# GCN layer and low-rank feed-forward: the graph tables from ranks in the sorted edge list, in chunks of 125 edges, in place of a histogram over all tiles

## The chip, the cores and the metric

One core of a Trainium2 chip runs the whole program. The metric is device time in microseconds (us), lower is better: the median of three runs of the kernel before is 1387.94 us.

## The reference, cut to what matters

```python
# x: 10000 x 1024 f32; src, dst: 12500 int32, sorted by dst (stable): 2500 random entries, and one self loop of each node
def gnn(x, src0, dst0, W, b):                  # n = 10000
    src, dst = concat(src0, arange(n)), concat(dst0, arange(n))   # a second self loop of each node
    deg  = segment_sum(1, dst, n)
    dinv = rsqrt(deg)
    h = x @ W
    return relu(segment_sum(h[src] * (dinv[src] * dinv[dst])[:, None], dst, n) + b)
def ffn(x, U1, V1, b1, U2, V2, b2):            # 1024 -> 256 -> 64, gelu, 64 -> 256 -> 1024
    return gelu(x @ U1 @ V1 + b1) @ U2 @ V2 + b2
x = x + gnn(layernorm(x), src, dst, W, b)
x = x + ffn(layernorm(x), ...)
```

In the drawn list an extra entry of a node stands ahead of the node's own loop, as the loops were appended before the stable sort.

## The kernel before, in words

**Main part.** The 10000 nodes lie in 79 tiles of 128 nodes. For a tile the kernel loads its own rows of x, gathers up to 64 rows of neighbours by an indirect DMA with the index table `nb_src`, gathers their degree factors with `nb_didx`, normalises both (`coefs`, `neighbour_rows`), adds the neighbours to their nodes by a product with a one-hot matrix made from `nb_row` (`neighbours`, `mix`), transposes (`turn_y`), splits into a high and a low part (`high_part`, `low_part`) and multiplies by W, split into `w_hi` and `w_lo`, in 48 matmuls per tile (`product`, L1038). Bias, ReLU, second norm and the feed-forward product follow. All engines run the same software pipeline over tiles: `steps` calls a `step` per tile, which does parts of up to five tiles in an order written out by hand; the tile loop is not touched by the diff, but for waits on the parts of W at tile 0.

**Before the tile loop** the tables must exist: `nb_src`, `nb_didx`, `nb_row` (for each of 64 slots of each tile: which row, whose factor, which node), `dinv` (factor of each node), and the flag `over_i`, which sends all engines to a second copy of the main part, `main(True)`, that treats edges one column at a time (`general`), where a tile has more neighbours than slots. The 12500 edges lie as 125 partitions by 100 columns (EP by EC). VectorE makes `in_tile` (L646: for each edge, 79 tiles wide, is it in the tile), 125x7900 elements. TensorE counts what lies in partitions above (L934), VectorE scans (L662), masks (L664) and folds 79 tiles to one rank per edge (L669, 7 steps). Then in 20 groups of 5 columns VectorE makes one-hots of the slot and the node (L680, L692; in late groups also of loops, L688), GpSimd multiplies the slot one-hots by two digits (L336), ScalarE makes loop one-hots for the early groups (L503, L508), and TensorE adds up degrees (L969), loops (L971) and slots (L981), 15 matmuls per group. VectorE decodes the sums (L713 to L728), raises `tables_ready`, takes the flag (L732, L733), computes the inverse root of the degrees (`inverse_root`, L611 to L623, L736 to L740), and loads the flag into a register and branches to `main(False)`. Its next instruction is the first `bn_stats` (L769).

**Other work before the loop.** SyncE loads the edges, the factors U1, U2, V1, V2 and the eight blocks of W, in this order; ScalarE rounds W to `w_hi` (L471), GpSimd takes `w_lo` (L326). TensorE transposes U1 (L926), and multiplies out U1 V1 (L941) and U2 V2 (L947); ScalarE copies these (L485, L487) and the row of b2 (L491); VectorE takes their low parts (L708, L743). GpSimd clears buffers, issues the first gathers (L369) and, when `dinv` has gone to memory (L282), the gathers of factors (L376). ScalarE clears three row buffers (L514).

**Queues.** Each engine runs its instructions in the order written. SyncE's own queue holds the plain DMAs, and a wait in it holds all later loads.

Of the kernel before, what the change touches and what calls it, by code (L numbers as in the profile page):

```python
# [17 lines left out]
def gcn_ffn(nc, x, src, dst, W, b, U1, V1, b1, U2, V2, b2, out):  # L18
    F32, F32R, F16, I32 = mybir.dt.float32, mybir.dt.float32r, mybir.dt.float16, mybir.dt.int32
    ALU = mybir.AluOpType  # L20
# [3 lines left out]
    P = 128  # L24
# [6 lines left out]
    EP = max(p for p in range(1, P + 1) if E % p == 0)  # L31
    EC = E // EP
# [4 lines left out]
    WB = 4  # L37
# [6 lines left out]
    GROUP = 5  # L44
    RING = 4
    TURNS = EC // (RING * GROUP)
    LATE = TURNS * 7 // 10
    assert EC == TURNS * RING * GROUP and 2 <= LATE < TURNS and GROUP * NT <= H2 and N <= 7 * 2048 and D == 1024 and FF <= 64 and H2 == 512

    ctx = ExitStack()  # L50
    with ctx:  # L51
# [3 lines left out]
        def sem(name):  # L55
# [25 lines left out]

        not_first = shared[:, 0:4 * D].bitcast(F16)[0:EP, 0:NT * EC]
        count = shared[:, 4 * D:8 * D].bitcast(F16)[0:EP, 0:NT * EC]
        count3 = count.rearrange("p (t c) -> p t c", c=EC)
        u1T = shared[:, 8 * D:10 * D].rearrange("p (r n) -> p r n", r=RC)
        v2_t = shared[:, 10 * D:12 * D].rearrange("p (r n) -> p r n", r=RC)
        w_stage = shared[:, 12 * D:16 * D].rearrange("p (k n) -> p k n", k=WB)
        hots = shared[:, 8 * D:12 * D].bitcast(F16)
        node_hot = hots[:, 0:RING * GROUP * P].rearrange("p (b g n) -> p b g n", b=RING, g=GROUP)
        slot_hot = hots[:, 3 * D:3 * D + RING * GROUP * SLOTS].rearrange("p (b g n) -> p b g n", b=RING, g=GROUP)  # L90
        slot_val = hots[:, 5 * D:5 * D + 2 * RING * GROUP * SLOTS].rearrange("p (b g v n) -> p b g v n", b=RING, g=GROUP, v=2)
        u1_t = shared[:, 12 * D:14 * D].rearrange("p (k r) -> p k r", k=KC)
        b2_t = shared[:, 18 * D:19 * D]

        (tq, empty, deg, dinv_a, dinv_y, dinv2, loops1, nb_from, nb_lo, nb_hi, code_i) = (
            shared[:, 14 * D + i * NT:14 * D + (i + 1) * NT] for i in range(11))
        nb_from, nb_lo, nb_hi, code_i = (a.bitcast(I32) for a in (nb_from, nb_lo, nb_hi, code_i))
        SMALL = 16 * D + 14 * EC
# [154 lines left out]
        def _(sp):  # L253
# [10 lines left out]
            for k in range(KC):  # L264
                if k == 2:
                    sp.wait_ge(u1T_ps, 1)
                if k >= WB:
                    sp.wait_ge(w_lo_ready, k - WB + 1)
# [879 lines left out]
```

## Time and profile before

| what | value |
|---|---|
| median of 3 runs | 1387.94 us (1387.36 to 1388.12) |
| profiled execution, span from first to last instruction | 1385.5 us |
| median less that span (no own time of the profiled execution stands in the profile) | 2.4 us |
| busy: PE / DVE / ACT / POOL | 93% / 82% / 52% / 62% of the span |
| first matmul of the main product (L1038) | 148.07 us after the start of the span |
| mean granted TensorE clock | 0.949 |

How to read it: PE is TensorE's matmuls, PEld its weight loads, DVE VectorE, ACT ScalarE, POOL GpSimd, SP SyncE; a "q" behind the name is that engine's sequencer. A timeline row gives the start, the time from the first start to the last end of a merged group, the engine, the line, the operation, output<-input with its shape, how many, and in brackets the idle time before it and what ended that. L12 is line 12 of the kernel before. A granted clock of 1.00 is 2.4 GHz, 0.50 is 1.2 GHz.

### The profile page before, as it was taken

Reading aid. Unit: us, or ns where it says so; the run is one execution under the profiler, and the core shown is the slowest. Engines: PE = TensorE matmul, PEld = TensorE weight load, DVE = VectorE, ACT = ScalarE, POOL = GpSimd, SP = SyncE. Lnnn points to the kernel's source line nnn. Section 1 sums busy time; section 2 is a strip of 40 time slices with the busy share of each in tenths; the row PEclk is TensorE's granted clock in tenths of the full one; section 3 lists DMA queues with packets and bytes.
Section 4 is the critical chain, followed back from the end, with each engine's and each line's share of the span. In section 5 each row is a group of like instructions: output and inputs, shape, how many; then the busy total and the mean of one; then the engine's idle time right before and its main releaser. Section 6 shows DMA issues by size and latency. Waiting matters only on the chain. (4 is left out here: it accounts for less than half of the span.)

```text
span 1385.5 us, 22485 instructions
## 1 busy us (share of the span) xinstructions
PE 1283.3 (93%) x6707; PEld 1076.2 (78%) x6707; DVE 1138.8 (82%) x2815; ACT 726.7 (52%) x960; POOL 852.5 (62%) x625
## 2 busy tenths in 40 slices
PE   4083899999999999999999999999999999999995
PEld 3062688888888888888888888888888888888884
DVE  8997778888888888888888888888888888888863
ACT  2701365555555555655555555555555555555542
POOL 8895466656665666566556655665666566656542
PEclk9555799999999999999999999999999999999996
DMA  5011122222222212222222232222222222222100
GB/s 189 6 56 42 41 76 78 94 73 91 73 101 76 93 75 98 74 91 75 99 76 88 77 103 74 90 78 96 75 93 74 101 78 90 80 96 85 57 31 32
DMA packets 39996, 110.01 MB, mean 79 GB/s; under 512 B 12462, under 2 KB 13550, under 8 KB 39960
## 3 DMA queue, kind: packets, MB, share of 16 engines
q1 hardware_dynamic: 26056, 89.03, 17.7%
q0 software_dynamic: 13904, 20.55, 4.9%
q8 instruction: 17, 0.28, 0.1%
q14 instruction: 19, 0.16, 0.0%
HBM read 89.47 MB, written 41.00 MB: 94 GB/s over the span
## 5 line engine op out<-in xcount | busy, mean ns | idle before, releaser
L1038 PE MATMUL ps_z<-w_lo,yt_hi 128*128 128x512 f32 x1264 | 510.0, 403 | 0.0
L1038 PE MATMUL ps_z<-w_hi,yt_hi 128*128 128x512 f32 x1264 | 503.1, 398 | 0.8 <-DVE yt_lo L852 0.7
L1038 PE MATMUL ps_z<-w_hi,yt_lo 128*128 128x512 f32 x1264 | 496.1, 393 | 0.0
L387 POOL TENSOR_TENSOR gn_r<-shared,in_tile 128x1024 fp32r<-128x1024 f32 x79 | 190.8, 2415 | 349.2 <-issue 274.6
L1038 PEld LDWEIGHTS ps_z<-w_hi,yt_hi 128*128 128x128 f32 x1264 | 237.8, 188 | 54.8 <-DVE yt_lo L852 1.4
L1038 PEld LDWEIGHTS ps_z<-w_hi,yt_lo 128*128 128x128 f32 x1264 | 238.5, 189 | 46.1
L1038 PEld LDWEIGHTS ps_z<-w_lo,yt_hi 128*128 128x128 f32 x1264 | 238.6, 189 | 41.9
L394 POOL TENSOR_TENSOR xt_r<-shared,xt_r 128x1024 fp32r<-128x1024 f32 x79 | 191.4, 2423 | 111.6 <-ACT shared L555 111.6
L831 DVE TENSOR_TENSOR shared<-ps_z,shared 128x512 f32<-128x512 f32 x158 | 109.3, 692 | 131.8 <-PE ps_z L1038 131.8
L402 POOL TENSOR_TENSOR shared<-shared 128x1024 f32<-128x1024 f32 x79 | 190.6, 2413 | 5.5 <-ACT shared L540 5.5
L546 ACT ACTIVATE shared<-shared,f_bi,f_sc 128x1024 f32<-128x1024 f32 x79 | 98.3, 1245 | 117.1 <-DVE f_bi L792 117.1
L562 ACT COPY h_sum<-ps_q 128x128 f32<-128x128 f32 x79 | 21.0, 266 | 192.2 <-PE ps_q L1069 192.2
L778 DVE BATCH_NORM_STATS2 ln_st<-shared 128x6 f32<-128x512 f32 x158 | 101.6, 685 | 16.6 <-POOL shared L402 14.4
L540 ACT ACTIVATE shared<-shared 128x1024 f32<-128x1024 f32 x79 | 84.0, 1063 | 54.3 <-DVE shared L831 54.3
L535 ACT CAST yt_hi<-ps_t 128x1024 fp32r<-128x1024 f32 x79 | 80.4, 1017 | 60.7 <-PE ps_t L1047 60.7
L521 ACT CAST in_tile<-shared 64x1024 fp32r<-64x1024 f32 x79 | 82.5, 1045 | 43.7 <-DVE shared L807 43.7
L769 DVE BATCH_NORM_STATS2 ln_st<-shared 128x6 f32<-128x512 f32 x158 | 100.8, 680 | 5.2 <-issue 5.2
L859 DVE TENSOR_TENSOR shared<-ps_q,shared 128x1024 f32<-128x1024 f32 x79 | 96.0, 1215 | 8.4 <-PE ps_q L1085 8.4
L846 DVE SCALAR_TENSOR_TENSOR shared<-ps_a,dinv,shared 128x1024 f32<-128x1024 f32 x79 | 100.9, 1277 | 1.5
L554 ACT CAST xt_r<-ps_t 128x1024 fp32r<-128x1024 f32 x79 | 80.4, 1017 | 38.8 <-PE ps_t L1058 38.7
L772 DVE BATCH_NORM_STATS2 ln_st<-shared 128x6 f32<-128x512 f32 x158 | 100.2, 676 | 0.0
L528 ACT ACTIVATE shared<-shared,x_bi,x_sc 128x1024 f32<-128x1024 f32 x79 | 98.4, 1246 | 2.1
(156 smaller groups left out, 2047.6 us busy)
## 6 DMA issues: line engine op xcount, KB each, us to landing
shared<-in_x SPq DMA_DIRECT2D x78, 512.0 KB, 3.3
out<-shared SPq DMA_DIRECT2D x78, 512.0 KB, 2.6
shared<-in_L_gnn_W SPq DMA_DIRECT2D x8, 512.0 KB, 3.3
shared<-in_x,idx_src POOLq DMA_INDIRECT x79, 4.3
g_dinv<-dinv_dram,idx_dinv POOLq DMA_INDIRECT x79, 3.1
shared<-in_L_ffn_U SPq DMA_DIRECT2D x1, 1024.0 KB, 5.7
shared<-in_L_ffn_V SPq DMA_DIRECT2D x1, 1024.0 KB, 7.3
shared<-in_L_gnn_b SPq DMA_DIRECT2D x1, 512.0 KB, 6.7
```

The source lines that it names most:

```text
L387: pool.tensor_tensor(gn_r[:, :], gn_t, gn_hi_t.bitcast(F32), ALU.subtract).then_inc(gn_lo, 1)
L394: pool.tensor_tensor(xt_r[:, :, 1, :], xt_t.rearrange("p (k n) -> p k n", k=KC), xt_r[:, :, 0, :].bitcast(F32), ALU.subtract).then_inc(xT_ ...
L402: pool.tensor_tensor(x1_t[:, j, :], z_t, x_t[:, j, :], ALU.add).then_inc(x1_ready, 1)
L528: act.activation(xs_t, x_t[:, j, :], ACT.Identity, bias=x_bi[:, j, :], scale=x_sc[:, j, :]).then_inc(xs_ready, 1)
L546: act.activation(x1n_t, x1_t[:, j, :], ACT.Identity, bias=f_bi[:, j, :], scale=f_sc[:, j, :]).then_inc(x1n_ready, 1)
L769: dve.bn_stats(ln_st[:, 1, h, :], x_t[:, aj, h * H2:(h + 1) * H2])
L772: ins = dve.bn_stats(ln_st[:, 2, h, :], g_t[:, aj, h * H2:(h + 1) * H2])
L778: ins = dve.bn_stats(ln_st[:, 0, h, :], x1_t[:, fj, h * H2:(h + 1) * H2])
L831: dve.tensor_tensor(z_t[:, cols], ps_z[:, cols], b_all[:, cols], ALU.add).then_inc(z_biased, 1)
L846: dve.scalar_tensor_tensor(y_t, ps_a[:, :], dinv[:, bass.ds(t, 1)], xs_t, ALU.mult, ALU.add).then_inc(y_ready, 1)
L859: dve.tensor_tensor(x1_t[:, j, :], ps_q[:, :], x1_t[:, j, :], ALU.add).then_inc(out_ready, 1)
L1038: mm = pe.matmul(ps_z[:, h * H2:(h + 1) * H2], y_part, w_part, start=(k == 0 and part == 0), stop=last)
```

## The change

The edges now lie as 100 chunks (CH, partitions) of 125 consecutive edges (CL, free). Chunk c is taken to touch only the 4 tiles (WIN) from FIRST[c] on. The rank of an edge in its tile is arithmetic: an edge's position, less the node's number within the tile, less the position where the tile begins (a running maximum along the free axis by one scan of 125 elements, and across chunks by one 100-column matmul, `carry`). Four per-edge rows and the rank are turned by TensorE. VectorE makes window digits (125x400, three times) and slot one-hots (125x6400 in 5 pieces, sources in PSUM and SBUF), and TensorE adds slots by 100 matmuls of 12 columns. One matmul with `fold` spreads the 64 slots to 128 partitions. Degrees come from the slot table: row one-hots (128x5120 in 4 pieces) and 40 matmuls of 2 columns; every node is taken to have one loop in the list, besides the added one. Anything that does not fit (order, window, rank, count of loops) raises the flag. DVE does the last two blocks of `w_lo`; W's first four blocks are loaded amid the factors; U1 V1 and U2 V2 now stand behind the table work in TensorE's queue; x tiles 2 and 3 are loaded later; DVE's low part of U1 V1 and its branch stand behind ScalarE's copies (`uv_ready` 4). The overflow path also changes.

On VectorE the scan of 125x7900, the fold over tiles, the loop of one-hots and the decoding of digits go. The diff, cut to its core, by engine:

```diff
-    EP = max(p for p in range(1, P + 1) if E % p == 0)
-    EC = E // EP
+    CL = max(p for p in range(1, P + 1) if E % p == 0)
+    CH = E // CL
+    CN = N // CH
+    WIN = 4
+    FIRST = [min(max((CN * c + CN // 2 + P // 2) // P - WIN // 2, 0), NT - WIN) for c in range(CH)]
+    PIECES = 5
+    SHARE = CH // PIECES
+    HT = (NT + 1) // 2
+    DPIECES = 4
+    DSHARE = HT // DPIECES
...
@@ SyncE @@
+            sp.dma_start(dst_x[1:CH - 1, 0:CL + 2], bass.AP(dst.tensor, dst.offset + CL - 1, [[CL, CH - 2], [1, CL + 2]])).then_inc(dst_in, 16)
...
+            for k in range(2):
+                load_w(k)
             sp.dma_start(u1_t, U1.rearrange("(k p) r -> p k r", p=P)).then_inc(u_in, 16)
             sp.dma_start(u2_t[0:FF, :], U2).then_inc(u_in, 16)
+            for k in range(2, 4):
+                load_w(k)
...
-            sp.wait_ge(most_ready, 1)
-            for t in range(B):
+            sp.wait_ge(slots_ps, 1)
+            for t in range(2):
                 load(0, t)
-            sp.wait_ge(hot_used, EC // GROUP)
-            sp.wait_ge(slot_used, EC // GROUP)
             sp.wait_ge(dinv_ready, 1)
             sp.dma_start(dinv_dram.rearrange("(p t) o -> p (t o)", p=P), dinv[:, :]).then_inc(dinv_out, 16)
+            sp.wait_ge(uv2_ps, 1)
             sp.dma_start(b_all, b.rearrange("(o n) -> o n", o=1).broadcast_to([P, D])).then_inc(b_all_in, 16)
+            sp.wait_ge(uv_ready, 4)
+            load(0, 2)
+            sp.wait_ge(uv_part, 2)
+            load(0, 3)
...
@@ GpSimd @@
+            for k in range(4):
+                split_low(k)
+            pool.wait_ge(slots_ps, 1)
             pool.memset(in_tile[:, 0:2 * D].bitcast(F32), 0.0).then_inc(g_zero, 1)
             pool.wait_ge(tables_ready, 1)
...
             gather_rows(0, 0)
+            for k in range(4, KC - 2):
+                split_low(k)
             pool.wait_ge(g_rest_zero, 1)
             gather_rows(0, 1)
...
@@ ScalarE @@
+            for k in range(5):
+                split_w(k)
             act.wait_ge(u1T_ps, 1)
             act.copy(u1T[:, 0, :], ps_t[:, :]).then_inc(u1T_sb, 1)
             act.copy(u1T[:, 1, :], ps_q[:, :]).then_inc(u1T_sb, 1)
...
+            for k in range(5, KC):
                 split_w(k)
+            act.wait_ge(g_zero, 2)
+            act.wait_ge(deg_ps, 1)
+            act.copy(shared[:, D:B * D], g_dinv[:, 0:1].to_broadcast([P, (B - 1) * D])).then_inc(g_rest_zero, 1)
             act.wait_ge(uv1_ps, 1)
...
@@ VectorE @@
+            chain(dve.tensor_tensor_scan(begin[:, 0:CL], starts[:, 0:CL], starts[:, 0:CL], 0.0, ALU.max, ALU.max))
+            dve.tensor_scalar(diag[:, 0:CH], ident[e, 0:CH], begin[:, CL - 1:CL], None, ALU.mult).then_inc(diag_ready, 1)
...
+            dve.wait_ge(carry_ps, 1)
+            chain(dve.tensor_reduce(carry[e, :], ps_a[0:CH, H2:H2 + CH], AX.X, ALU.max))
+            dve.scalar_tensor_tensor(neg_rank[:, 0:CL], begin[:, 0:CL], carry[e, :], quota[:, 0:CL], ALU.max,
+                                     ALU.subtract).then_inc(rank_ready, 1)
...
+            for d in range(3):
+                ins = dve.tensor_tensor(digits[:, :, :, d], by_edge[:, 1 + d, :, None].to_broadcast([CL, CH, WIN]), in_window, ALU.mult)
+            ins.then_inc(digits_ready, 1)
+            dve.wait_ge(rank_turned, 1)
+            for q in range(PIECES):
+                cols = slice(q * SHARE, (q + 1) * SHARE)
+                dve.tensor_tensor(slot_hot[f, cols, :], by_rank[:, cols, None].to_broadcast([CL, SHARE, SLOTS]),
+                                  iota_neg[f, None, :].to_broadcast([CL, SHARE, SLOTS]), ALU.is_equal).then_inc(slot_ready, 1)
...
+            dve.scalar_tensor_tensor(nb_didx[:, :], table[:, :, 1], float(NT), table[:, :, 0], ALU.mult,
+                                     ALU.add).then_inc(tables_ready, 1)
+            for q in range(DPIECES):
+                cols = slice(q * DSHARE, (q + 1) * DSHARE)
+                dve.tensor_tensor(row_hot[:, cols, :], iota_16[:, None, :].to_broadcast([P, DSHARE, P]),
+                                  slot_row[:, cols, None].to_broadcast([P, DSHARE, P]), ALU.is_equal).then_inc(row_ready, 1)
...
+            dve.wait_ge(deg_ps, 1)
...
+            norms(2.0).then_inc(dinv_ready, 1)
+
+            dve.wait_ge(w_hi_ready, KC)
+            for k in range(KC - 2, KC):
+                dve.tensor_tensor(w_lo[:, k, :], w_stage[:, k % WB, :], w_hi[:, k, :].bitcast(F32),
+                                  ALU.subtract).then_inc(w_lo_top, 1)
             dve.wait_ge(uv_ready, 4)
             dve.tensor_tensor(uv1[:, :, 1, :], ps_t[:, 0:KC * FF].rearrange("p (k f) -> p k f", k=KC),
                               uv1[:, :, 0, :].bitcast(F32), ALU.subtract).then_inc(uv_part, 1)
...
@@ TensorE @@
+            for c in range(CH):
+                if c % SHARE == 0:
+                    pe.wait_ge(slot_ready, c // SHARE + 1)
+                mm = pe.matmul(ps_z[0:SLOTS, 3 * FIRST[c]:3 * (FIRST[c] + WIN)], slot_hot[0:CL, c, :],
+                               digits[:, c].rearrange("p w d -> p (w d)"), start=False, stop=(c == CH - 1), skip_group_check=True)
+            mm.then_inc(slots_ps, 1)
+            pe.wait_ge(slots_sb, 1)
+            pe.wait_ge(fold_ready, 4)
+            pe.matmul(ps_z[:, H2:H2 + 3 * NT], fold[0:SLOTS, :], slots_t[0:SLOTS, :], start=True, stop=True).then_inc(table_ps, 1)
+            pe.wait_ge(faults_ready, 1)
+            pe.matmul(ps_a[0:1, H2 + 128:H2 + 130], ones[0:CH, :], faults[0:CH, 0:2], start=True, stop=True).then_inc(faults_ps, 1)
+
             pe.wait_ge(u_in, 64)
...
+            for t in range(HT):
+                if t % DSHARE == 0:
+                    pe.wait_ge(row_ready, t // DSHARE + 1)
+                mm = pe.matmul(ps_z[:, H2 + 256 + 2 * t:H2 + 256 + 2 * t + 2], row_hot[:, t, :], halves[:, :], start=True, stop=True)
+            mm.then_inc(deg_ps, 1)
             pe.wait_ge(u1T_sb, 2)
...
+                    if isinstance(m, int) and t == 0 and h == part == 0:
+                        pe.wait_ge(w_lo_ready, min(k + 1, KC - 2))
+                        wait(pe, w_lo_top, k + 3 - KC)
```

## Rows read from the trace of the kernel before

**Rows 1.** The page's parts 1 and 2: TensorE's busy time, and its clock in 40 slices.

```profile
PE 1283.3 (93%) x6707; PEld 1076.2 (78%) x6707; DVE 1138.8 (82%) x2815; ACT 726.7 (52%) x960; POOL 852.5 (62%) x625
...
PEclk9555799999999999999999999999999999999996
```

**Rows 2.** Busy time by window: the window's length, then each engine's busy us.

```profile
200.00:400.00 200.00, 200.00 (x1044) 169.60 (x1043) 167.65 (x445) 112.85 (x143) 123.23 (x91) 1.00 0.24 85
```

**Rows 3.** Waits of TensorE from 148 us on: total, times, longest.

```profile
PE ps_z L1038 <- DVE yt_lo L852: 0.7, 1, 0.7
```

**Rows 4.** Timeline of VectorE, 0 to 115 us: how the tables are made.

```profile
3.63 0.26 DVE L628 TENSOR_SCALAR shared<-shared 125x100 int32<-125x100 int32 x1 [3.63 <-DMA src_i<-in_src]
...
12.25 8.39 DVE L646 TENSOR_TENSOR in_tile<-iota_t,shared 125x7900 f16<-125x7900 f16 x1
20.55 2.40 DVE L648 SCALAR_TENSOR_TENSOR shared<-shared 125x100 f32<-125x100 f32 x1
...
32.42 16.62 DVE L662 TENSOR_TENSOR_SCAN shared<-shared 125x7900 f16<-125x7900 f16 x1
...
55.33 11.45 DVE L669 TENSOR_TENSOR shared<-shared 125x3900 f16<-125x3900 f16 x7
...
67.74 0.82 DVE L692 TENSOR_TENSOR shared<-iota,shared 125x640 f16<-125x640 f16 x1
...
113.17 1.34 DVE L692 TENSOR_TENSOR shared<-iota,shared 125x640 f16<-125x640 f16 x1
```

**Rows 5.** Timeline of all engines, 119 to 149 us: from the tables to the product.

```profile
119.94 0.18 DVE L618 TENSOR_SCALAR shared<-shared 128x79 int32<-128x79 int32 x1
...
121.19 1.22 POOL L369 DMA_INDIRECT shared<-in_x,idx_src  x1 [0.58 <-POOL idx_dinv L360]
...
122.50 0.33 SPq L282 DMA_DIRECT2D dinv_dram<-dinv  x1
...
122.91 0.28 DVE L740 SCALAR_TENSOR_TENSOR own_bi<-shared 128x79 f32<-128x79 f32 x1
...
123.22 1.22 DVE L743 TENSOR_TENSOR uv_b<-shared,uv_b 1x1024 fp32r<-1x1024 f32 x1
126.28 1.00 POOL L376 DMA_INDIRECT g_dinv<-dinv_dram,idx_dinv  x1 [2.35 <-DMA dinv_dram<-dinv]
...
129.62 1.29 DVE L769 BATCH_NORM_STATS2 ln_st<-shared 128x6 f32<-128x512 f32 x2 [5.17 <-issue]
...
136.89 2.35 POOL L387 TENSOR_TENSOR gn_r<-shared,in_tile 128x1024 fp32r<-128x1024 f32 x1 [4.07 <-ACT in_tile L521]
...
148.07 0.79 PE L1038 MATMUL ps_z<-w_hi,yt_hi 128*128 128x512 f32 x1 [0.73 <-DVE yt_lo L852]
```

**Rows 6.** Timeline of GpSimd, 13 to 32 us: four low parts of W.

```profile
13.04 18.73 POOL L326 TENSOR_TENSOR w_lo<-shared,w_hi 128x1024 fp32r<-128x1024 f32 x4 [0.36 <-ACT w_hi L471]
```

**Rows 7.** The page's costliest groups: busy us, mean ns of one, idle before.

```profile
L387 POOL TENSOR_TENSOR gn_r<-shared,in_tile 128x1024 fp32r<-128x1024 f32 x79 | 190.8, 2415 | 349.2 <-issue 274.6
...
L831 DVE TENSOR_TENSOR shared<-ps_z,shared 128x512 f32<-128x512 f32 x158 | 109.3, 692 | 131.8 <-PE ps_z L1038 131.8
...
L859 DVE TENSOR_TENSOR shared<-ps_q,shared 128x1024 f32<-128x1024 f32 x79 | 96.0, 1215 | 8.4 <-PE ps_q L1085 8.4
```

**Rows 8.** Timeline of TensorE, 10 to 71 us.

```profile
10.72 1.94 PE L926 MATMUL ps_t<-ident,shared 128*128 128x128 f32 x8 [10.72 <-DMA shared<-in_L_ffn_V]
...
26.32 3.69 PE L941 MATMUL ps_t<-shared 128*128 128x64 f32 x32
29.85 3.65 PE L947 MATMUL ps_q<-shared 128*128 128x512 f32 x8
...
70.12 0.91 PE L981 MATMUL ps_a<-in_tile,shared 125*128 125x79 f16 x5 [0.36 <-POOL shared L336]
```

**Rows 9.** Timeline of ScalarE, 33 to 37 us.

```profile
33.54 1.01 ACT L487 CAST uv_a<-ps_q 128x1024 fp32r<-128x1024 f32 x1 [2.90 <-PE ps_q L947]
34.57 2.10 ACT L491 CAST uv_b<-shared 1x1024 fp32r<-1x1024 f32 x2
```

More of the change, by code:

```diff
@@ L89, in gcn_ffn @@
[L89 to L96, printed above, removed]
@@ new lines, in gcn_ffn @@
+        edge = [shared[0:CH, D + i * P:D + i * P + P] for i in range(16)]
+        dst_x, tile_x, low_i, hi_i, lo_i = (a.bitcast(I32) for a in edge[0:5])
+        dst_i, next_i = dst_x[:, 1:CL + 1], dst_x[:, 2:CL + 2]
+        is_loop, is_last, own, starts, begin, quota, hi_f, lo_f, neg_rank, wrong, diag = edge[5:16]
+        row_hot = shared[:, D:4 * D].bitcast(F16)[:, 0:HT * P].rearrange("p (t n) -> p t n", n=P)
+        in_window = shared[:, 4 * D:5 * D].bitcast(F16)[0:CL, 0:CH * WIN].rearrange("p (c w) -> p c w", w=WIN)
@@ L470, in split_w @@
                 act.wait_ge(w_in[k], 16)
-                act.copy(w_hi[:, k, :], w_stage[:, (k + 2) % WB, :]).then_inc(w_hi_ready, 1)
-            for k in range(2):
+                act.copy(w_hi[:, k, :], w_stage[:, k % WB, :]).then_inc(w_hi_ready, 1)
+            for k in range(5):
                 split_w(k)
@@ L696, in one_hots @@
-            def one_hots(q, late):
-                for r in range(RING):
-                    slot_rows(q * RING + r, r)
-                    hot_rows(q * RING + r, r, late)
-            one_hots(0, False)
-            for start, end in ((1, LATE), (LATE, TURNS)):
-                with dve.Fori(start, end) as q:
-                    one_hots(q, start == LATE)
+            dve.wait_ge(consts, 7)
+            dve.tensor_scalar(tile_x[:, 0:CL + 1], dst_x[:, 0:CL + 1], 7, None, ALU.arith_shift_right)
@@ L976, in slots @@
-            def slots(g, r):
-                pe.wait_ge(slot_val_ready, g * 2 + 2)
-                for k in range(GROUP):
-                    c = g * GROUP + k
-                    mm = pe.matmul(ps_a[:, H2:H2 + NT], slot_val[0:EP, r, k], in_tile3[0:EP, :, bass.ds(c, 1)],
-                                   start=is_at(c, 0), stop=is_at(c, EC - 1))
-                mm.then_inc(slot_used, 1)
-            def both(q, late):
-                for r in range(RING):
-                    degrees(q * RING + r, r, late)
-                    slots(q * RING + r, r)
@@ L990, in _ @@
-            turns(both)
-            pe.wait_ge(uv_part, 1)
-            pe.wait_ge(most_ready, 1)
-            pe.transpose(ps_t[0:1, 2 * P:3 * P], most[:, :], ident[:, :]).then_inc(most_ps, 1)
-            pe.wait_ge(tq_ready, 1)
-            for bank, digit in enumerate((ident[:, 0:SLOTS], ident[:, SLOTS:P])):
-                for half in range(2):
-                    mm = pe.matmul(ps_t[half * SLOTS:(half + 1) * SLOTS, bank * H2:bank * H2 + NT], digit, tq[:, :],
-                                   start=True, stop=True)
```

495 lines of the change are left out of this document (234 added, 261 removed).

## The prediction

> **What bounds the kernel now.** The page first: TensorE is busy 93% of the span, and its clock digits show the low level (0.5) only in slices 2 to 4, from 35 to 138 us, with a mixed slice behind them and one at the end [rows 1]. The windows then say what kind of bound that is: from 200 to 400 us TensorE is busy 200.00 of 200 us, while VectorE has 167.65 and GpSimd 123.23 [rows 2]. The list of waits from 148 us on holds one wait of 0.7 us before the product [rows 3] and nothing else until the tail. So the program is two parts: a prologue up to the first matmul of the product at 148.07 us [rows 5], and 1385.5 - 148.07 = 1237.4 us of an unbroken TensorE queue. The diff leaves the second part as it is. What counts is the one instant at which that first matmul can start; each us there is a us of the total.
>
> The prologue's timelines show who sets that instant. VectorE hardly rests from 3.63 to 114 us: the tile compare of 8.39 us, the scan of 16.62, the seven fold steps of 11.45, then the groups of one-hots from 67.74 to 114.5 [rows 4]. The tables and the norms follow up to 123.2; then a low part (1.22 us), a gap of 5.17 us with no releaser, which is the load of the flag and the branch, and the first norm statistics at 129.62; from there a fixed chain of VectorE, ScalarE, GpSimd and TensorE steps takes 148.07 - 129.62 = 18.45 us to the first matmul [rows 5].
>
> **The change, part by part.** Removed: all of VectorE's table work with 7900 or more elements per partition and the 20 groups, with their partners on GpSimd, ScalarE and TensorE. Added is a new chain, which I lay out from zero.
>
> (1) Start, 4.7 us. Before, VectorE began at 3.63, when the source indices had come [rows 4]; they are now the fourth DMA instead of the second, with 0.4 us or so (0.33 for the issue of `dinv` [rows 5]) for each, and GpSimd's short constants come first too. I take 4.7, bounds 4 and 7.
>
> (2) Per-edge arithmetic on 125 columns. The twelve chained operations from L618 to L740 take 123.19 - 119.94 = 3.25 us for 79 columns, 0.27 each [rows 5]. There are 23 up to `edge_ready`, some ten of them chained; the others I take at half. 10 x 0.27 + 13 x 0.14 = 4.5. The scan shrinks to 125/7900 of its 16.62 us [rows 4], 0.26. To 9.2 us; all 23 at 0.27 would be 6.2 us, the upper bound. Carry, rank, window test and the turns on TensorE: about six steps of 0.27, 1.5 us. To 10.7.
>
> (3) Digits, three operations and the window test, 400 elements each. The nearest rows have a PSUM source as here: 1215 ns for 1024, 692 for 512, so 1.02 ns for a further element and 0.17 fixed [rows 7]. Up to 0.48 each, 1.9 us. To 12.6.
>
> (4) Slot one-hots: 6400 elements by 1.02 and five starts, 7.0 us. To 19.6. TensorE follows piece by piece; behind the last there are 20 matmuls. The nearest took 0.91 us for five [rows 8], with 79 columns and 128 weight columns; here 12 and 64, so I take half, 1.8 us, bounds 1.0 and 3.6. To 21.4.
>
> (5) Copy, `fold` matmul, copy, six table operations: ten steps at 0.27 and a little for the 237 columns, 3.2 us. `tables_ready` at 24.6.
>
> (6) Row one-hots, 5120 elements with both sources in SBUF. The tile compare ran at 8.39/7900 = 1.06 ns per element [rows 4]: 5.4 us. GpSimd stands beside it with blocks 4 and 5 of `w_lo`. Four such blocks took 18.73 us beside the tile compare [rows 6], 4.7 each, where this form takes 2.4 in the loop [rows 7]; and VectorE's small operation at 20.55 took 2.40 us instead of 0.27 [rows 4]. So the two take turns. I add one block, 2.4 us; bounds none and two blocks, 4.8. To 32.4. The last ten degree matmuls 0.9 by the row of (4), to 33.3.
>
> The Trainium skill, "SBUF — State Buffer", section "SBUF: two separate sides", says that VectorE and GpSimd share a port pair under an exclusive lock, which a VectorE operation takes against a GpSimd one that reads SBUF only if it uses a two-port mode or has two SBUF inputs. That agrees with the 2.40 us above. By it (4), with one input in PSUM, pays nothing, which is the sum as it stands; were (4) locked too, it would be the third rival below.
>
> (7) The projections. U1 V1 and U2 V2 have moved behind the degrees in TensorE's queue. 3.69 + 3.65 = 7.3 us [rows 8] at the high clock; at the low one 14.7. From 35 to 138 us the clock was low before [rows 1], but here TensorE has transposed U1 and worked in short bursts just ahead; I take 8.5. To 41.8. Before, this lay far ahead of the tables and cost nothing; its cover is gone. ScalarE copies after it: 1.01 + 2.10 [rows 9], 3.2 with the wake-ups; its clearing of three buffers, three times the 1.01 us of a 1024-column copy, ends about 36, hidden by the first projection. To 45.0. VectorE's two low parts, 0.7 by the 512-column row [rows 7] and 1.22 [rows 5]: to 46.9.
>
> (8) Beside (7), covered: norms, 13 operations from 33.5 to 37; `dinv` to memory and the first gather of factors, 126.28 - 122.50 = 3.8 us [rows 5], so 41; two gathers, 2.3, to 43.3, and GpSimd's own branch; VectorE's two blocks of `w_lo` at 1.2 each, to 39.5. If (7) were nothing, this would set the branch: VectorE at 39.5 instead of 46.9. The row gather of tile 0 goes out at 26, W's last block is released by GpSimd's fourth low part (about 18), and x tiles 2 and 3, later in SyncE's queue now, are asked for after VectorE's branch. The bias row likewise. SyncE's two early x loads need only `slots_ps`.
>
> (9) Branch 5.2 us, to 52.1; the chain, 18.45, to 70.6. The chain starts on a cold TensorE before and after; GpSimd arrives earlier than VectorE, as before.
>
> Sum: first product at 70.6 us instead of 148.07, 77.5 less. 1385.5 - 77.5 = 1308.0 for the span of one execution. The median of the runs, 1387.94, lies 2.4 above the span of the profiled execution, whose own time isn't given; with the same offset 1310.4, say 1310.5.
>
> **Rivals.** A, everything small is faster: no turn-taking in (6), tiny matmuls at 1.0, projections at 7.3, start at 4: 2.4 + 0.8 + 1.2 + 0.7 and up to 3 from (2) and (5), whose steps of 0.27 are chained ones: 8 us off, 1302.5. For it: most steps really are not chained. Against: GpSimd is loaded. Chance 0.20.
>
> B, the clock is low during the projections: 14.7 instead of 8.5, 1316.7. For it: the low clock from 35 us on under light work [rows 1], and the degree matmuls are two columns wide. Against: the dense transposes ahead. Chance 0.18.
>
> C, the port is contended wherever GpSimd works on the first four blocks (9 to 19 us): the one-hots of 640 elements slowed from 0.82 to 1.34 us beside GpSimd [rows 4]; 6400 elements at that rate take 13.4 us instead of 7.0, and two small operations held 2.4 us each add 4.8: 11.2 more, 1321.6. Against: those sources lay in SBUF, and GpSimd's 2.4 us in the loop [rows 7] hold while VectorE is 84% busy, largely with PSUM sources. Chance 0.10.
>
> D, slower: the flag. One edge outside its chunk's four tiles, a tile with over 64 extra edges, or a count of own loops that is not 10000, sends all engines to `main(True)`. There GpSimd issues two indirect DMAs of 1.22 and 1.00 us [rows 5] for each of 125 columns in each of 79 tiles, some 22,000 us more. One such edge decides. Against: the inputs are fixed; the fullest tile has 52 extra edges, the chunks reach the first and the last tile of their windows but not beyond, and every node has its loop. Chance 0.01. The other road to slower, a tile loop 77.5/79 = 1.0 us longer per tile, would need a new wait in a part that isn't edited: 0.01.
>
> E, the change does not do what it says, as something holds the start (a late W block, GpSimd's gather of tile 1 behind `g_rest_zero`) until the old instant: 0.01.
>
> **How the numbers follow.** Forecast 0.49, about 1306 to 1315; A 0.20, B 0.18, C 0.10, D, the longer loop and E 0.01 each. The range takes the forecast, A with its bounds, B, and C at its middle: 1298 to 1324. Faster by over 0.2% (2.8 us, about what a measurement can tell from no change) 0.97, within it 0.01, slower 0.02.
>
> **What would show it.** In the new trace: the first L1038-type matmul near 71 us and no new TensorE wait after it; slot one-hots of 1.4 us each; row one-hots interleaved with GpSimd's blocks; TensorE's projections between 33 and 42 with their pitch telling the clock; VectorE idle before its low part of U1 V1 for 5 us or more, then a gap of 5 us before `bn_stats`. The forecast is wrong if VectorE is not waiting for the projections there, if the slot pieces take over 2 us, or if the loop shows a wait.

## The result, and the profile after

The changed kernel takes **1308.89 us** (median of 4 runs, 1308.38 to 1310.16) against 1387.65 us for the kernel before (median of 4 runs, 1385.09 to 1388.12) on the same chip: a ratio of 0.9437, 95% interval 0.9424 to 0.945. The forecast was 1310.5 in 1298 to 1324.

| from a profiled execution | before | after |
|---|---|---|
| span | 1385.5 us | 1307.1 us |
| first matmul of the product | 148.07 us | 73.15 us (forecast 70.6) |
| from there to the issue of the last store | 1234.91 us | 1231.53 us (forecast: no change) |
| from that issue to the end of the span | 2.48 us | 2.45 us |

So 74.9 us came from the prologue, 2.6 less than forecast, and 3.4 from the product part, where the diff changes no instruction. The two misses nearly cancel by luck, to 0.9 us of the span (1307.1 for 1308.0); the total is closer than the steps are. The median lies 1.6 under the forecast, and the other 0.7 of that is the step from the span to the median, taken as 2.5 and measured as 1.8.

The page after, parts 1 and 2, against [rows 1]:

```profile
PE 1248.8 (96%) x6530; PEld 1056.5 (81%) x6530; DVE 1062.4 (81%) x2784; ACT 704.6 (54%) x888; POOL 772.4 (59%) x589
...
PEclk9689999999999999999999999999999999999996
```

Busy time by window after (length, then PE, PEld, DVE, ACT, POOL, then the granted clock, DMA share, GB/s), against [rows 2]:

```profile
30.00:34.00 4.00, 1.81 (x35) 1.25 (x34) 4.00 (x5) 3.66 (x6) 3.81 (x3) 0.98 0.00 0
34.00:44.00 10.00, 10.00 (x46) 8.45 (x47) 9.52 (x18) 4.67 (x4) 7.15 (x6) 0.50 0.22 61
44.00:51.00 7.00, 2.24 (x5) 0.68 (x4) 2.71 (x4) 3.09 (x3) 3.86 (x6) 0.99 0.33 99
51.00:78.00 27.00, 9.27 (x23) 6.37 (x24) 20.85 (x56) 5.58 (x5) 10.55 (x11) 0.50 0.21 66
200.00:400.00 200.00, 200.00 (x1046) 170.04 (x1045) 167.93 (x449) 113.42 (x146) 123.63 (x92) 1.00 0.25 87
```

The last row says that the product part is again an unbroken TensorE queue, with 1046 matmul starts in 200 us where there were 1044. The second and third say that the projections ran at the low level until 44 us.

The timeline after, in order of time, which answers to [rows 4, 5, 6, 8, 9]:

```profile
4.29 0.35 DVE L641 TENSOR_SCALAR shared<-shared 100x126 int32<-100x126 int32 x1 [4.29 <-POOL halves L347]
7.15 4.72 POOL L364 TENSOR_TENSOR w_lo<-shared,w_hi 128x1024 fp32r<-128x1024 f32 x2
7.28 2.37 DVE L660 TENSOR_SCALAR rel<-shared,first_f 100x125 f32<-100x125 int32 x1
9.58 2.37 DVE L661 TENSOR_SCALAR shared<-src_i 100x125 int32<-100x125 int32 x1
...
13.43 4.67 POOL L364 TENSOR_TENSOR w_lo<-shared,w_hi 128x1024 fp32r<-128x1024 f32 x2 [1.56 <-ACT w_hi L503]
...
16.51 7.06 DVE L682 TENSOR_TENSOR in_tile<-ps_a,iota_neg 125x1280 f16<-125x1280 f32 x5
23.62 1.24 PE L951 MATMUL ps_z<-shared,in_tile 125*64 125x12 f16 x20 [0.17 <-DVE in_tile L682]
...
28.04 0.26 DVE L711 SCALAR_TENSOR_TENSOR nb_didx<-shared 128x79 int32<-128x79 f32 x1
28.21 5.69 DVE L716 TENSOR_TENSOR shared<-iota,slot_row 128x1280 f16<-128x1280 f16 x4
28.52 1.22 POOL L381 COPY idx_src<-nb_src 128x1 int32<-128x1 int32 x1 [2.65 <-DVE nb_didx L711]
...
33.96 0.42 PE L972 MATMUL ps_z<-halves,shared 128*128 128x2 f16 x10 [1.00 <-DVE shared L716]
34.25 7.07 PE L977 MATMUL ps_t<-shared 128*128 128x64 f32 x32
34.70 5.39 DVE L629 TENSOR_SCALAR shared<-shared 128x79 int32<-128x79 int32 x1
35.35 4.68 POOL L364 TENSOR_TENSOR w_lo<-shared,w_hi 128x1024 fp32r<-128x1024 f32 x2
...
41.11 5.13 PE L983 MATMUL ps_q<-shared 128*128 128x512 f32 x8
...
46.27 1.01 ACT L521 CAST uv_a<-ps_q 128x1024 fp32r<-128x1024 f32 x1 [4.34 <-PE ps_q L983]
47.31 2.10 ACT L525 CAST uv_b<-shared 1x1024 fp32r<-1x1024 f32 x2
...
49.45 0.69 DVE L741 TENSOR_TENSOR uv<-ps_t,uv 128x512 fp32r<-128x512 f32 x1 [4.26 <-ACT uv_b L525]
...
54.69 1.29 DVE L769 BATCH_NORM_STATS2 ln_st<-shared 128x6 f32<-128x512 f32 x2 [3.30 <-issue]
...
73.15 0.79 PE L1037 MATMUL ps_z<-w_hi,yt_hi 128*128 128x512 f32 x1 [0.74 <-DVE yt_lo L852]
```

Read down it. Two operations of 100x125, whose like takes 0.28 beside nothing, take 2.37 each, exactly while GpSimd makes two blocks of `w_lo` (7.15 to 11.87). GpSimd's next two blocks, from 13.43, hold nobody: VectorE then works from PSUM. During the row one-hots it is GpSimd that is held: a copy of one element takes 1.22 where the same copy takes 0.19 at 39.95. Then GpSimd's blocks 4 and 5 (35.35 to 40.03) hold the first operation of the norms, which takes 5.39; it had started at 34.70, while GpSimd's indirect DMA (34.11 to 35.31) was running. TensorE, alone on its way, needs 12.0 us for the projections (34.25 to 46.24). VectorE waits 4.26 for the copies behind them, and its branch takes 3.30.

### The profile page after: what moved, and what is told of

Its sections match the earlier page's. It is cut to its first block and busy times, and to the rows that moved or that the text cites. A ratio compares the mean times of both kernels' runs of the same rounds, so it can differ in the third digit from the quotient of the medians.

```text
span 1307.1 us, 21601 instructions
## 1 busy us (share of the span) xinstructions
PE 1248.8 (96%) x6530; PEld 1056.5 (81%) x6530; DVE 1062.4 (81%) x2784; ACT 704.6 (54%) x888; POOL 772.4 (59%) x589
## 5 line engine op out<-in xcount | busy, mean ns | idle before, releaser
L846 DVE SCALAR_TENSOR_TENSOR shared<-ps_a,dinv,shared 128x1024 f32<-128x1024 f32 x79 | 100.9, 1278 | 1.2
```

What stands on the lines that cost most here:

```text
L846: dve.scalar_tensor_tensor(y_t, ps_a[:, :], dinv[:, bass.ds(t, 1)], xs_t, ALU.mult, ALU.add).then_inc(y_ready, 1)
```

## The experiments

Twelve kernels, each an edit of the changed kernel. "First product" and "product part" (from there to the issue of the last store) are of the profiled execution, to be read against 73.15 and 1231.53.

| run | median us (range) | ratio, 95% interval | first product | product part |
|---|---|---|---|---|
| a1_project_early | 1305.56 (1305.36 to 1305.82) | 0.9411, 0.9395 to 0.9426 | 69.25 | 1231.99 |
| a2_low_parts_later | 1305.52 (1305.42 to 1306.16) | 0.941, 0.9394 to 0.9426 | 70.06 | 1231.78 |
| a3_warm_degrees | 1305.71 (1305.0 to 1306.07) | 0.9412, 0.9397 to 0.9428 | 69.73 | 1231.00 |
| a4_slots_twice | 1316.78 (1316.75 to 1317.22) | 0.9492, 0.9477 to 0.9508 | 81.29 | 1231.18 |
| b1_all_together | 1299.64 (1296.1 to 1300.14) | 0.9358, 0.9342 to 0.9373 | 64.53 | 1231.33 |
| b2_no_lock_at_norms | 1304.75 (1304.53 to 1305.39) | 0.9404, 0.9389 to 0.942 | 68.48 | 1231.81 |
| b3_addresses_shifted | 1315.03 (1314.66 to 1316.34) | 0.9476, 0.946 to 0.9492 | 74.63 | 1237.43 |
| b4_branch_flipped | 1306.17 (1305.72 to 1306.86) | 0.9414, 0.9398 to 0.9429 | 69.98 | 1231.91 |
| c1_checks_moved_flipped | 1299.26 (1298.98 to 1300.5) | 0.9376, 0.9361 to 0.9392 | 61.35 | 1231.94 |
| c2_w_behind_factors | 1308.11 (1307.96 to 1308.41) | 0.9438, 0.9422 to 0.9453 | 72.84 | 1230.96 |
| c3_shift_1024 | 1309.03 (1308.28 to 1309.52) | 0.9445, 0.9429 to 0.9461 | 72.13 | 1231.84 |
| d1_only_vector_branch | 1297.27 (1296.53 to 1298.44) | 0.9351, 0.9336 to 0.9367 | 59.55 | 1231.64 |

Each ratio is against the kernel before on the same chip (medians 1386.19 to 1388.12). The product part lies within 1230.96 and 1231.99 in all of them but one.

**a1_project_early: is the end set by the projections?** U1's and U2's transposes move ahead of the slots, U1 V1 ahead of the degrees.

```diff
+            pe.wait_ge(u_in, 32)
+            for r in range(RC):
+                for k in range(KC):
+                    mm = pe.transpose((ps_t, ps_q)[r][:, k * P:(k + 1) * P], u1_t[:, k, r * P:(r + 1) * P], ident[:, :])
...
             pe.wait_ge(slot_ready, 1)
...
+            pe.wait_ge(u1T_sb, 2)
+            pe.wait_ge(v_in, 32)
...
+            mm.then_inc(uv1_ps, 1)
...
             for t in range(HT):
```

> The new kernel with U1's transposes ahead of the slot matmuls and U1 V1 ahead of the degree matmuls in TensorE's queue; U2 V2 stays behind. Theory (the projections, no longer covered, hold VectorE's branch): VectorE's wait of 4.26 us before the low part of U1 V1 goes, the first product comes at 68.9 us instead of 73.15, total 1304.6 us against 1308.9. Rival (GpSimd's two gathers of factors and the index path are as late): no gain, under 1 us.

VectorE's wait of 4.26 ahead of its low part (L741) is gone, that operation starts at 45.10, 4.35 earlier, and the first product comes 3.90 earlier: the projections did set the end. The 0.45 between the two is the gap at the branch, 3.76 instead of 3.30. U1 V1 itself ran no faster: moved ahead of the degrees it took 7.09, and the row one-hots covered it.

**a2_low_parts_later: what do the two held operations cost?** GpSimd's first blocks wait for the rank.

```diff
+            pool.wait_ge(rank_ready, 1)
             for k in range(4):
                 split_low(k)
```

> The new kernel with GpSimd's first low part of W held until the ranks are ready. Theory (two small VectorE operations are locked out for 2.37 us each at 7.3 and 9.6 us, and the table chain sets the end): both take 0.2 us, tables_ready comes some 4.2 us earlier, first product near 69, total 1304.7. Rival (W's blocks bound the prologue, so holding them costs): the fifth block of W is released 1 to 2 us later, and the total rises by 0 to 2 us.

VectorE in this run:

```profile
7.29 0.28 DVE L661 TENSOR_SCALAR rel<-shared,first_f 100x125 f32<-100x125 int32 x1
...
23.96 5.69 DVE L717 TENSOR_TENSOR shared<-iota,slot_row 128x1280 f16<-128x1280 f16 x4
...
30.45 5.38 DVE L630 TENSOR_SCALAR shared<-shared 128x79 int32<-128x79 int32 x1
...
45.60 0.69 DVE L742 TENSOR_TENSOR uv<-ps_t,uv 128x512 fp32r<-128x512 f32 x1 [4.67 <-ACT uv_b L526]
...
51.61 1.29 DVE L770 BATCH_NORM_STATS2 ln_st<-shared 128x6 f32<-128x512 f32 x2 [4.06 <-issue]
```

The held operation is back at 0.28 and the row one-hots start 4.25 earlier (23.96 for 28.21). Of that 3.85 are left at the low part (45.60 for 49.45), as U2 V2 took 5.54 for 5.13, and 3.1 at the first product, as the branch took 0.76 longer. The norms are held as before, at no cost: the projections cover them.

**a3_warm_degrees: what does the clock cost?** This kernel adds four spare 128-column matmuls behind each of the first three pieces of degree matmuls; nothing reads their result.

```diff
+                if t % DSHARE == DSHARE - 1 and t < HT - 1:
+                    for _ in range(4):
+                        pe.matmul(ps_z[:, 256:384], ident[:, :], fold[:, :], start=True, stop=True)
```

> The new kernel with four spare 128-column matmuls after each of the first three pieces of degree matmuls, into an unused bank. Theory (the projections took 12.0 instead of 7.3 us as the clock fell to 0.50 at 34 us, just as they began): the clock stays at 1.00, the projections end near 42, VectorE's wait of 4.26 us goes, first product near 69, total 1304.6. Rival (the clock falls anyway, or the spare matmuls delay the degrees): projections stay at 12 us, total same or up to 1.5 us more.

TensorE's timeline in this run:

```profile
33.88 1.14 PE L975 MATMUL ps_z<-fold,ident 128*128 128x128 f32 x8
34.86 0.39 PE L972 MATMUL ps_z<-halves,shared 128*128 128x2 f16 x10
35.11 3.77 PE L980 MATMUL ps_t<-shared 128*128 128x64 f32 x32
38.71 3.65 PE L986 MATMUL ps_q<-shared 128*128 128x512 f32 x8
```

Its window from 35 to 42.5 us:

```profile
35.00:42.50 7.50, 7.36 (x51) 5.10 (x47) 6.87 (x11) 3.78 (x4) 6.26 (x6) 1.00 0.22 50
```

The same 40 matmuls take 7.3 us instead of 12.0 at a granted clock of 1.00, which is the price at the high level in [rows 8]. The spare work costs 0.9 (the last degree piece at 34.86 for 33.96), and 3.4 reach the first product: the wait for the copies is down to 0.40, and the branch took 0.46 longer. The clock is thus the cause of the long projections, and not a slower operand.

**a4_slots_twice: do the slot one-hots stand on the path?** Each piece is computed a second time into the same place.

```diff
+                chain(dve.tensor_tensor(slot_hot[f, cols, :], by_rank[:, cols, None].to_broadcast([CL, SHARE, SLOTS]),
+                                        iota_neg[f, None, :].to_broadcast([CL, SHARE, SLOTS]), ALU.is_equal))
                 dve.tensor_tensor(slot_hot[f, cols, :], by_rank[:, cols, None].to_broadcast([CL, SHARE, SLOTS]),
```

> The new kernel with each of the five slot one-hot pieces computed twice. Theory (the table chain on VectorE is on the path): 7.0 us and five small waits more, total 1316.3, first product near 80.5. Rival (part of it is covered by transfers of W or by GpSimd): less than 4 us more.

The doubled pieces take 1.48 each, and the row one-hots start at 35.86 instead of 28.21: the five more cost 7.65 there, so this work stands on the path one for one, with nothing beside it. The first product moves by 8.14, as U2 V2 took 6.20 instead of 5.13 (the clock came back later within it) and the gap at the branch was 2.73 instead of 3.30.

**b1_all_together.** The edits of a1 and a2, all six of GpSimd's blocks early, and U2 V2 ahead of U1 V1, both ahead of the degrees.

```diff
+            pool.wait_ge(rank_ready, 1)
+            for k in range(KC - 2):
                 split_low(k)
...
+            mm.then_inc(uv2_ps, 1)
...
+            mm.then_inc(uv1_ps, 1)
...
             for t in range(HT):
```

> U1's transposes ahead of the slots, GpSimd's low parts held until the ranks are ready and all six done before the tables, U2 V2 and then U1 V1 ahead of the degrees, ScalarE's copies of them ahead of its clearing. Theory (three things add up behind one another: the lock at the edge stage 4.2 us, the projections 4.3, the lock at the norms some 5 once the projections no longer cover it): first product near 61.6 us, total 1297.4. Rival (GpSimd's gathers or its memset behind six blocks take over): 64 to 67 us, total 1300 to 1303.

GpSimd, VectorE and TensorE in this run:

```profile
19.21 4.70 POOL L364 TENSOR_TENSOR w_lo<-shared,w_hi 128x1024 fp32r<-128x1024 f32 x2 [0.90 <-ACT w_hi L502]
19.24 2.47 DVE L684 TENSOR_TENSOR shared<-shared 100x124 f32<-100x124 int32 x1
21.63 2.30 DVE L685 TENSOR_TENSOR shared<-shared 99x1 f32<-99x1 int32 x1
...
26.64 5.60 PE L973 MATMUL ps_q<-shared 128*128 128x512 f32 x8
32.08 3.68 PE L978 MATMUL ps_t<-shared 128*128 128x64 f32 x32
...
45.99 1.29 DVE L768 BATCH_NORM_STATS2 ln_st<-shared 128x6 f32<-128x512 f32 x2 [1.83 <-issue]
```

The wait for the copies is gone and the norms are free, but the lock has moved: blocks 4 and 5 now hold two checks of the edge list (L684, L685), which stand ahead of the tables. Row one-hots start at 28.23, as in the changed kernel. What a2 gained there is lost again, and the first product comes at 64.53 where the theory had 61.6. That is in the range of the rival, but not by its cause: GpSimd waits for the tables, and not the other way round.

**b2_no_lock_at_norms.** The kernel of a1, with all six blocks early but without the wait for the rank.

```diff
             for k in range(4):
-                split_low(k)
...
+            for k in range(KC - 2):
+                split_low(k)
```

> The kernel of a1_project_early with GpSimd's blocks 4 and 5 done ahead of the tables, beside the slot one-hots. Theory (one-hots with a PSUM source take no lock; the norms' first operation, held 5.0 us, then takes 0.2; but the wait of 5 us was covered by U2 V2 and its copies): the norms come 5 us earlier, VectorE waits for the copies instead, total 1305.0 against 1305.56, gain 0.3 to 1. Rival (the held norms were on the path): total 1300.6.

First product 68.48, 0.77 better than a1. The norms are free, but a check (L683) is held for 2.06 and there is again a wait of 2.67 for the copies. As expected, freeing the norms is worth little while something else covers them.

**b3_addresses_shifted and c3_shift_1024: why is the product part shorter?** `in_tile` shrank from 7900 to 6400 columns in the change, so what lies behind it in SBUF moved. Both kernels make it wider, b3 (below, first) by 1400 bytes and c3 by 1024, and touch nothing else.

```diff
-        in_tile = sb("in_tile", [P, max(CH * SLOTS, 6 * D)], F16)
+        in_tile = sb("in_tile", [P, 7100], F16)
...
+        in_tile = sb("in_tile", [P, 6912], F16)
```

> The new kernel with in_tile 7100 columns wide instead of 6400, so that every tensor behind it lies 1400 bytes further, at the old distance from 64-byte borders. The tile loop takes 1237.4 us from the first product to the end in the kernel before and 1234.0 in the new one, with the same instructions. Theory (addresses decide): it takes 1237.4 again, total 1312.3. Rival (addresses don't matter): 1233.4 to 1234.4, total 1308.9.

> The new kernel with in_tile 6912 columns wide, so that every tensor behind it lies 1024 bytes further, at the same distance from 64-byte borders as in the new kernel. In b3, 1400 bytes made the part from the first product on 1239.9 us instead of 1234.0. Theory (what counts is the place against small borders): 1234 us, total 1308.9. Rival (any shift counts): another value by over 1 us.

One VectorE operation that runs once per tile (L846), with its first and last start. Before:

```profile
L846 DVE SCALAR_TENSOR_TENSOR shared<-ps_a,dinv,shared x79: 1273/1276/1285, 142.4 to 1329.1; 128x1024 f32<-128x1024 f32 x79
```

After:

```profile
L846 DVE SCALAR_TENSOR_TENSOR shared<-ps_a,dinv,shared x79: 1273/1277/1285, 67.5 to 1250.8; 128x1024 f32<-128x1024 f32 x79
```

b3_addresses_shifted:

```profile
L846 DVE SCALAR_TENSOR_TENSOR shared<-ps_a,dinv,shared x79: 1273/1276/1286, 69.0 to 1258.1; 128x1024 f32<-128x1024 f32 x79
```

c3_shift_1024:

```profile
L846 DVE SCALAR_TENSOR_TENSOR shared<-ps_a,dinv,shared x79: 1273/1276/1285, 66.5 to 1250.1; 128x1024 f32<-128x1024 f32 x79
```

78 tiles take 1186.7, 1183.3, 1189.1 and 1183.6 us. So 1400 bytes of shift alone cost 5.8 us and 1024 bytes cost 0.3. TensorE has no wait in it: from 200 to 1200 us it is busy all the time in both, with 5221 matmul starts in the changed kernel and 5193 in b3. The theory of b3 had the direction, not the size: 1237.4 from the first product to the end, and it took 1239.9. That addresses can move the product part by more than the 3.4 us in question is shown; that they are the whole of those 3.4 us is the likeliest reading and no more, as no run put the changed kernel at the old addresses. What property of the address decides is open: the shift before against after (3000 bytes) and that of b3 leave the same remainder by 64, but cost 3.4 and 5.8; besides, the change added and removed small tensors behind the large ones, so not all buffers moved by 3000, while b3 moves them all by 1400.

**b4_branch_flipped: what is the gap at the branch?** VectorE's code of the usual case now stands first, so that it falls into it.

```diff
-            with dve.If(over > 0):
-                main(True)
+            with dve.If(over < 1):
+                main(False)
```

> The new kernel with VectorE's branch turned around, so that the ordinary main part is the code that follows the branch and the overflow part the one jumped to. Theory (the 3.30 us between VectorE's low part and its first norm statistics are mostly the fetch of the jump's target): the gap falls to 1.0 to 1.5, total 1306.9. Rival (the gap is the load of the flag): 3.3 us, total 1308.9.

VectorE in this run:

```profile
50.28 1.22 DVE L743 TENSOR_TENSOR uv_b<-shared,uv_b 1x1024 fp32r<-1x1024 f32 x1
51.53 1.29 DVE L769 BATCH_NORM_STATS2 ln_st<-shared 128x6 f32<-128x512 f32 x2
```

No gap is left of the 3.30 us, and the first product comes 3.17 earlier. The gap was the jump over the code of the other case, not the load of the flag, whose instruction is still there. The Trainium skill, "Runtime: NRT & Kernel Launch", section "Instruction fetch mechanics", says that a taken branch to code outside what is at hand forces a fetch before execution goes on; the traces agree. In each of the eleven kernels with the branch as it was, a load of 8 KB of instructions starts behind the branch, 1.7 to 2.3 us ahead of the first statistics (at 52.81 in the changed kernel); here none does between the two. (A load names no engine, so this goes by its time.) The record of the branch instruction also shows what the gap leaves out: it stands at 50.38 in the changed kernel, while VectorE still works on its low parts. From there to the first statistics it takes 4.31, and 3.75 to 5.47 in the eleven; the gap is what is left of that behind the work already queued.

**c2_w_behind_factors.** W's loads go back behind those of the factors, so GpSimd's first blocks come after the per-edge arithmetic.

```diff
-            for k in range(2):
-                load_w(k)
             sp.dma_start(u1_t, ...)
```

> The new kernel with all of W loaded behind the factors U1 to V2, as in the kernel before. Theory (the early W blocks cost more than they give, since GpSimd's first two low parts then meet VectorE's edge stage; late blocks are covered): both operations of 2.37 us take 0.2, tables_ready near 24 us, total 1305.5, as in a2_low_parts_later. Rival (W's blocks are needed early): the last blocks come too late for the norms or the copies, total 1309 to 1312.

GpSimd and VectorE in this run:

```profile
12.22 7.06 DVE L678 TENSOR_TENSOR in_tile<-ps_a,iota_neg 125x1280 f16<-125x1280 f32 x5
13.66 9.31 POOL L360 TENSOR_TENSOR w_lo<-shared,w_hi 128x1024 fp32r<-128x1024 f32 x4 [6.46 <-ACT w_hi L499]
19.20 1.56 DVE L681 TENSOR_TENSOR shared<-shared 100x124 f32<-100x124 int32 x1
20.69 2.29 DVE L682 TENSOR_TENSOR shared<-shared 99x1 f32<-99x1 int32 x1
```

Neither theory held: the four blocks run unhindered beside the slot one-hots, 2.33 each, the one-hots take 7.06 as ever, and the last two blocks hold the checks. The tables gain 0.92 (row one-hots from 27.29), and the first product moves by 0.31 only, as U2 V2 took 6.19. Three runs (b1, b2, c2) thus say the same: moving the blocks moves the lock to the next small SBUF operation.

**c1_checks_moved_flipped.** b1, with the checks behind the tables, U1 V1 behind the degrees, and the branches of VectorE, GpSimd and TensorE flipped as in b4.

```diff
-            dve.tensor_tensor(wrong[:, 0:CL - 1], dst_i[:, 0:CL - 1], next_i[:, 0:CL - 1], ALU.is_gt)
...
                                      ALU.add).then_inc(tables_ready, 1)
+            dve.tensor_tensor(wrong[:, 0:CL - 1], dst_i[:, 0:CL - 1], next_i[:, 0:CL - 1], ALU.is_gt)
...
-            with pe.If(over > 0):
-                main(True)
+            with pe.If(over < 1):
+                main(False)
```

> b1_all_together with the nine checks of the flag's inputs moved from ahead of the slot table's copy to behind tables_ready, U1 V1 behind the degrees, and the branches of VectorE, GpSimd and TensorE turned around. In b1 the checks met GpSimd's blocks 4 and 5 and were held 2.47 and 2.30 us. Theory (that lock had moved there and held the tables): tables_ready near 24 instead of 28.2 us, no gap at the branch, first product near 58.7, total 1294.4 against 1299.6. Rival (GpSimd's gathers of factors set the start once VectorE is early): first product 60 to 63, total 1296 to 1299.

First product 61.35 where 58.7 was expected: U1 V1 behind the degrees fell to the low clock again (7.09), with a wait of 1.63 for its copy, and the lock had moved once more, to an index operation behind the slots (L689, 2.39). From the first product to the end it took 2.1 us longer too. The tile loop has 0.4 in that (product part 1231.94); but from the issue of the last store to the end it took 4.13 us, where all other kernels so far took 2.4 to 2.5.

**d1_only_vector_branch.** c1, with U1 V1 ahead of the degrees as in b1 and only VectorE's branch flipped.

```diff
-            with dve.If(over > 0):
-                main(True)
+            with dve.If(over < 1):
+                main(False)
...
             with pe.If(over > 0):
                 main(True)
```

> This is c1 with two things put back: U1 V1 stands ahead of the degrees in TensorE's queue, as in b1, and the branches of GpSimd and TensorE stand as they were; only VectorE's stays flipped. Theory (the prologue and the loop are separate, and what cost c1 2.1 us behind the first product was the flipped branch of TensorE or GpSimd, which puts the loop's code elsewhere): U1 V1 takes 3.7 at the high clock as in b1, so VectorE's wait of 1.63 for its copy goes and the first product comes at 61.35 - 1.6 = 59.7 or, if the degree matmuls then come later and hold the norms by what U1 V1 takes past the row one-hots, at 61; the rest takes 1233.4 to 1234.4 again, so 1295 to 1297 by the time of one run. Rival (the rest took longer in c1 because the product began at 61 us while the clock had yet to rise, or by the moved matmul of the checks): first product at 60 to 61 and the rest still 1236, 1298 to 1299.

VectorE, GpSimd and TensorE in this run:

```profile
21.32 2.39 DVE L689 SCALAR_TENSOR_TENSOR didx_e<-shared 100x125 int32<-100x125 int32 x1
...
26.90 5.69 DVE L715 TENSOR_TENSOR shared<-iota,slot_row 128x1280 f16<-128x1280 f16 x4
27.04 6.63 POOL L392 DMA_INDIRECT shared<-in_x,idx_src  x1 [0.48 <-POOL idx_dinv L383]
27.63 3.68 PE L976 MATMUL ps_t<-shared 128*128 128x64 f32 x32
...
41.11 1.29 DVE L768 BATCH_NORM_STATS2 ln_st<-shared 128x6 f32<-128x512 f32 x2
...
59.55 0.79 PE L1038 MATMUL ps_z<-w_hi,yt_hi 128*128 128x512 f32 x1 [0.75 <-DVE yt_lo L851]
```

The prologue came as the theory said, 59.55, and the time is that of neither side alone: the product part is 1231.64, and the end again comes late, 3.93 after the issue of the last store. The branch and semaphore instructions in the traces, which the page does not count, show that the two late ends differ. SyncE sees the last store done 1.94 us after its issue in d1, as in the changed kernel, but 3.19 after it in c1. And VectorE is the last to finish in both, at 3.91 in d1, where the other four are done at 2.4, and at 4.11 in c1, where they are done at 3.7. The late store, 1.25 of the 1.7 us in c1, is absent in d1, where the branches of TensorE and GpSimd and the place of U1 V1 were put back; which of these delayed it, and how, stays open. VectorE's late finish belongs to its own program: flipping its branch moves the jump over the overflow code to the end of the program. There VectorE's next instruction comes 2.8 us behind the branch in b4 and d1 and 3.0 in c1, where it follows at once if the branch is not flipped. In b4 that is over before the store has landed, and costs nothing. In c1 and d1 the last instruction comes another 2.3 us later, each time 1.7 us behind a further load of 8 KB of instructions; why not in b4 no run shows.

This kernel beats both the one before and the changed one by most: 1297.27 us, 11.6 less than the changed kernel.

## Why the prediction was near, and where its steps failed

By its own steps, each as a length, forecast against measured:

| step | forecast | measured | difference |
|---|---|---|---|
| (1) start | 4.7 | 4.29 | -0.4 |
| (2), (3) to the first slot one-hot | 7.9 | 12.22 | +4.3 |
| (4) slot one-hots and the last TensorE piece | 8.8 | 8.35 | -0.5 |
| (5) tables | 3.2 | 3.44 | +0.2 |
| (6) row one-hots, degrees, to the projections | 8.7 | 5.95 | -2.8 |
| (7) projections | 8.5 | 11.99 | +3.5 |
| (7) ScalarE's copies, VectorE's low parts | 5.1 | 5.15 | 0 |
| (9) branch | 5.2 | 3.30 | -1.9 |
| (9) chain | 18.45 | 18.46 | 0 |
| product part | 1237.4 to the end | 1233.98 to the end | -3.4 |

**Step (2) failed** for want of the lock. The prediction took turn-taking from [rows 4, 6] and charged it in step (6) alone; rival C had the two small operations held at 2.4 each, and that half of it came true (2.37 twice). Its other half did not: the slot one-hots take 7.06 whether GpSimd works beside them (13.43 on) or not, as (4) said. a2 shows the price, 4.25 at the tables. In (3) the digits took 2.65 (13.86 to 16.51) for 1.9; 0.4 of that is a slip, as 400 elements at 1.02 ns and 0.17 fixed make 0.58 each and not 0.48. The rest of (2) was 0.7 shorter than forecast.

**Step (6) failed** in its place: the one-hots are not held. GpSimd's queue has index copies ahead of its blocks, these were held instead, and the blocks came after, against the norms of step (8). The norms and VectorE's blocks behind them ended at 45.19 instead of 39.5. That costs nothing while the projections cover it (a2, b2). The order of GpSimd's queue would have told this.

**Step (7) was mis-sized**: 11.99 for 8.5. It reasoned that the transposes just ahead would keep the clock up. They had raised it when they were done (at 30.4 us; they themselves took 0.24 each, where those of the loop take 0.12). But the granted clock fell at 33.8, 0.4 us before U1 V1 began, behind thirty degree matmuls with up to 1.0 us of idle time between the pieces. Of rival B, which put 14.7 on this, two thirds came true: (11.99 - 7.3)/(14.7 - 7.3) = 0.63. a3 removes it.

**Step (9), the branch**, was taken over whole from [rows 5], as the load of the flag and the branch. b4 shows that all of it is the jump. Its gap differs from trace to trace: 2.78 and 4.40 in c3 and b3, whose instructions are those of the changed kernel, and 1.83 in b1, where 3.5 us of the jump pass beside queued work. Steps (1), (4), (5), the copies and the chain held within 0.5 us, and the cover of (8) held. Rival A asked for every small thing to go well; the held operations and the clock ruled it out.

**The product part** was said to stay. It lost 3.4 us, most likely by the addresses, a term that the prediction did not have; b3 shows that addresses can do as much, not that they did it here.

## What to carry to other kernels

When long work is removed from one engine's queue, list for each neighbour engine's long SBUF operation which short operation it will now run beside, over its whole course: the lock does not go away, it moves, and only what is on the path pays. Ask of each matmul that moves behind sparse work at which clock it will run, and put the likely case of a branch first, but look at the end of the program for the jump that this moves there. Judge a gain of some 3 us in a program of 1300 by the first product and the product part separately: a moved buffer alone can make 6. Below some 1 us the first product says nothing either: U2 V2 took 4.64 to 5.53 and the gap at the branch 2.78 to 4.40 in three kernels with the same instructions (c3, the changed kernel, b3).

## What the runs showed of the hardware

- An operation of VectorE on 100x125 elements in SBUF takes 0.28 us alone and 2.37 beside one GpSimd block of 2.36 us, 5.39 beside two; a block itself keeps 2.33 to 2.36. In the other direction the row one-hots hold a GpSimd copy of one column to 1.2 to 1.5 us instead of 0.2, and its indirect DMA to 6.63 instead of 1.0 (d1). With a PSUM source neither is held (c2: 9.31 for four blocks beside 7.06). The Trainium skill, "SBUF — State Buffer", section "SBUF: two separate sides", says that whoever starts first gets the shared pair for the whole instruction; the traces agree where one operation meets one block. The first operation of the norms, though, started during an indirect DMA of GpSimd and was not let in between that, the first and the second block.
- In the changed kernel 32 matmuls of 64 columns, back to back, took 7.07 us at a granted clock of 0.50, and the clock rose only within the 512-column ones behind them. Where U2 V2 went first (b1), U1 V1 took 3.68.
- Ahead of the first clock event of a trace (30.4 us after the start here, 23.5 before) the page prints 1.00, but the transposes at 26.63 to 30.3 took 0.24 us each, twice what they take in the loop at the high level: that first stretch of the row is not a measurement.
- Shifting buffers by 1400 bytes made the product part 5.9 us longer, spread over the whole loop with no wait of TensorE; by 1024 bytes, 0.3.
- VectorE's jump over the code of a branch's other case takes 3.75 to 5.47 us from the branch instruction to the next operation (eleven traces), less what was queued ahead of it; with the likely case first there is none (b4, c1, d1), but one of 2.8 to 3.0 us at the end of the program.
